# Eight result slots instead of four in the expert loop, with ScalarE's slot from a register

**Trace summary.** The page is one execution under the profiler, slowest core; times in us unless marked ns, Lnnn a source line. Parts: engine busy times, 40 slices in busy tenths (PEclk is TensorE's granted clock), DMA queues, the critical chain, the costliest instruction groups (busy, mean ns, idle before and its releaser), DMA issues.

```text
span 753.8 us, 24103 instructions
## 1 busy us (share of the span) xinstructions
PE 704.4 (93%) x3618; PEld 579.3 (77%) x3619; DVE 566.0 (75%) x1357; ACT 433.8 (58%) x1047; POOL 377.3 (50%) x298
## 2 busy tenths in 40 slices
PE   7999989988679699999999999999999999999994
PEld 5466555555579599998988998898898889888893
DVE  4678878887766488878777878777888788867772
ACT  1765655643226366656666666665666666655652
POOL 2006777777775534445454454435543454444454
PEclk9999999999569999999999999999999999999997
DMA  8998787798888999999999999999999999999995
GB/s 291 352 362 281 280 287 301 273 313 285 305 283 223 216 217 240 226 225 245 214 210 244 225 222 226 214 242 219 247 237 256 208 241 239 244 230 216 206 154 80
DMA packets 176579, 184.29 MB, mean 244 GB/s; under 512 B 36992, under 2 KB 128896, under 8 KB 176544
## 3 DMA queue, kind: packets, MB, share of 16 engines
q0 software_dynamic: 30976, 73.48, 42.8%
q1 hardware_dynamic: 120848, 72.29, 36.8%
q10 hardware_dynamic: 24720, 38.15, 15.5%
HBM read 92.25 MB, written 91.60 MB: 244 GB/s over the span
## 4 chain that ended last, share of the span: by engine, by line
SPq 31%; PE 21%; issue 17%; DMA 13%; POOL 9%; ACT 3%; DVE 2%; DVEq 1%; ACTq 1%; POOLq 0%
SPq L323 17%; POOL x_sorted L544 9%; SPq L328 5%; SPq L471 4%; PE bank L1585 4%; PE bank L1575 4%; PE bank L1576 4%; DMA x_all<-x_sorted 3%; DMA x_sorted<-xn_kept,slots 3%; SPq L416 3%; DMA ctx_all<-in_ctx_dram 2%; DMA out_dram<-ctx_all,x_all 2%; PE bank L1547 2%; DMA x_sorted<-pad_rows 1%; PE bank L1550 1%
## 5 line engine op out<-in xcount | busy, mean ns | idle before, releaser
L613 POOL DMA_INDIRECT out_dram<-ctx_all,x_all x144 | 240.2, 1668 | 272.8 <-issue 141.4
L1575 PE MATMUL bank<-gu_hi,xT_hi 128*128 x576 | 196.4, 341 | 7.9 <-ACT xT_hi L823 6.7
L1576 PE MATMUL bank<-gu_lo,xT_hi 128*128 x576 | 196.5, 341 | 0.0
L836 ACT ACTIVATE ctx_all<-bank 128x512 f32<-128x512 f32 x144 | 85.9, 596 | 115.9 <-issue 83.5
L544 POOL DMA_INDIRECT x_sorted<-xn_kept,slots x96 | 101.4, 1056 | 88.5 <-DMA x_sorted<-pad_rows 55.6
L1585 PE MATMUL bank<-gu_hi,xT_lo 128*128 x576 | 138.5, 363 | 0.0
L1575 PEld LDWEIGHTS bank<-gu_hi,xT_hi 128*128 128x128 f32 x576 | 109.7, 190 | 17.5 <-issue 11.3
L1208 DVE SCALAR_TENSOR_TENSOR probT<-probT,x_all,bank 128x192 f32<-128x192 f32 x144 | 59.4, 413 | 82.4 <-ACT probT L841 77.7
L1576 PEld LDWEIGHTS bank<-gu_lo,xT_hi 128*128 128x128 f32 x576 | 109.9, 191 | 5.3
L1193 DVE STREAM_TRANSPOSE x_all<-x_all 128x512 f32<-128x512 f32 x146 | 103.8, 711 | 11.5 <-DMA x_all<-x_sorted 7.1
L1198 DVE TENSOR_TENSOR xT_lo<-x_all,xT_hi 128x512 fp32r<-128x512 f32 x146 | 100.0, 685 | 2.2 <-ACT xT_hi L823 1.9
(11 more groups left out here) (225 smaller groups left out, 1094.6 us busy)
## 6 DMA issues: line engine op xcount, KB each, us to landing
x_all<-x_sorted SPq DMA_DIRECT2D x580, 64.0 KB
gu_raw<-in_w_gate_up_dram ACTq DMA_DIRECT2D x28, 768.0 KB
down_raw<-in_w_down_dram ACTq DMA_DIRECT2D x28, 512.0 KB
x_sorted<-pad_rows SPq DMA_DIRECT2D x1, 8720.0 KB, 32.1
x_sorted<-pad_rows SPq DMA_DIRECT2D x8, 545.0 KB, 8.9
x_all<-in_x_dram SPq DMA_DIRECT2D x8, 512.0 KB, 4.9
ctx_all<-in_ctx_dram SPq DMA_DIRECT2D x8, 512.0 KB, 6.4
out_dram<-x_all SPq DMA_DIRECT2D x8, 512.0 KB, 5.9
```

The lines of the kernel that those rows point to most:

```text
L613: pool.indirect_dma_start(out=out, out_offset=bass.IndirectOffsetOnAxis(ap=xw[:, k, E:E + 1].bitcast(I32), axis=0), in_=y_sb[:, i, :], in_ ...
L836: act_e.activation(y_sb[:, i, :], bank[6 + i % 2][:], ACT.Copy).then_inc(S["y_evac"], 1)
L1575: pe.matmul(out_gu, xT_hi[:, s, c * P:(c + 1) * P], gate_up(gu_hi, c), start=(c == 0), stop=False)
L1576: pe.matmul(out_gu, xT_hi[:, s, c * P:(c + 1) * P], gate_up(gu_lo, c), start=False, stop=False)
```

**Timings so far.**

| | value |
|---|---|
| median of three runs | 755.56 us |
| the profiled execution's own time | 755.64 us |
| its span in the trace | 753.8 us |
| mean granted TensorE clock | 0.974 of full speed |
| TensorE busy | 704.4 us (93%) |
| VectorE busy | 566.0 us (75%) |
| ScalarE busy | 433.8 us (58%) |
| GpSimd busy | 377.3 us (50%) |
| L613, the adds to `out`: GpSimd | 144 of 1668 ns |
| L836, ScalarE copies y to its slot | 144 of 596 ns |
| packets of the software queue / of two hardware queues | 42.8% / 36.8% and 15.5% of 16 DMA engines |

**Task.**

```python
def _L0_ffn_ref(x, gate_w, w_gate, w_up, w_down):
    TOP_K = 8
    B, S, H = x.shape                  # 8, 256, 512; E = 32, I = 192
    xt = x.reshape(-1, H)
    routing_weights = jax.nn.softmax((xt @ gate_w.T).astype(jnp.float32), axis=-1)
    top_w, top_idx = jax.lax.top_k(routing_weights, TOP_K)
    full_w = jnp.zeros_like(routing_weights).at[rows, top_idx].set(top_w)
    full_w = full_w / jnp.clip(full_w.sum(axis=-1, keepdims=True), 1e-09, None)
    g = jax.nn.silu(jnp.einsum('th,ehi->eti', xt, w_gate))
    u = jnp.einsum('th,ehi->eti', xt, w_up)
    y = jnp.einsum('eti,eih->eth', g * u, w_down)
    out = jnp.einsum('eth,te->th', y, full_w)
    return out.reshape(B, S, H)

x = x + xattn(_layernorm(x), ctx_2048, ...)
x = x + _L0_ffn_ref(_layernorm(x), gate_w, w_gate, w_up, w_down)
```

**Modification.**

`y_sb` has eight slots in `ctx_all`, which is free by then. ScalarE's loop has a body of four tiles, so that the slot of a tile is `4 * half + k`, where `half` is the parity of the group; it is put in a register. Tile t has slot (t + 2) mod 8. Each of the four semaphores now serves two slots: `evac_y` waits for the add from its slot eight tiles earlier, GpSimd waits before each add until the one four tiles earlier has landed, so that a semaphore never counts two adds at once, and SyncE waits, before it loads gates and row numbers into one of 16 blocks, until the add that used that block has landed. ScalarE's loop has its first twelve tiles, instead of eight, outside.

```diff
@@ -115,7 +115,7 @@
 
         last_rows = prob[:].rearrange("p a t -> p (a t)")[:, 0:U * RW].rearrange("p (u w) -> p u w", u=U)
 
-        y_sb = ctx_all[:, 0:4, :]
+        y_sb = ctx_all[:, 0:8, :]
         xg = x_all[:, 0:4, :]
         xb = x_all[:, SLOTS:SLOTS + 2, :]
         xw_rows = x_all[:, SLOTS + 2:SLOTS + 4, :].rearrange("p a f -> p (a f)")[:, 0:BLOCKS * (E + 1)]
@@ -292,12 +292,12 @@
                         step(eight, k)
             return turns
 
-        def run_quarters(eng, turns, step):
-
-
-            for k in range(SLOTS):
+        def run_quarters(eng, turns, step, first=SLOTS // 4):
+
+
+            for k in range(4 * first):
                 step(k // 4, k % 4)
-            with eng.Fori(SLOTS // 4, LEAST // 4) as q:
+            with eng.Fori(first, LEAST // 4) as q:
                 for k in range(4):
                     step(q, k)
             with eng.Fori(LEAST // 4, NT // 4) as q:
@@ -355,6 +355,10 @@
             eng.wait_ge(S["tables_ready"], 1)
             turns = load_turns(eng)
             wait_apart(eng, passed, *((added[i], 16 * turns) for i in range(4)))
+
+        def y_slot(j):
+
+            return (j + 2) % 8
 
         def gu_half(w, h):
 
@@ -485,6 +489,8 @@
                     load_xw(sp, rows, i, k)
                     return
                 load_x_part(sp, rows, i, range(HC))
+                if not is_before(eight, k, BLOCKS):
+                    wait_apart(sp, "sp_passed", (added[i], 16 * (SLOTS // 4 * eight + k // 4 - BLOCKS // 4 + 1)))
                 block = (SLOTS * eight + k) % BLOCKS if type(eight) is int else SLOTS * sp.snap((eight + k // SLOTS) & 1, min_val=0, max_val=1) + k % SLOTS
                 load_xw(sp, rows, i, block)
 
@@ -603,6 +609,8 @@
 
                     wait_apart(pool, "pool_passed", *((added[n], 16 * q + 16 * (n < i)) for n in range(4)))
 
+                wait_apart(pool, "pool_passed", (added[i], 16 * q))
+
                 if type(sixteen) is int and k < FIXED:
                     others_added()
                 else:
@@ -611,7 +619,7 @@
                         others_added()
                 wait_apart(pool, "pool_passed", (S["y_evac"], j + 1))
                 pool.indirect_dma_start(out=out, out_offset=bass.IndirectOffsetOnAxis(ap=xw[:, k, E:E + 1].bitcast(I32), axis=0),
-                                        in_=y_sb[:, i, :], in_offset=None, compute_op=ALU.add).then_inc(added[i], 16)
+                                        in_=y_sb[:, y_slot(k), :], in_offset=None, compute_op=ALU.add).then_inc(added[i], 16)
 
             turns = load_turns(pool)
             add_tile(0, 0)
@@ -768,6 +776,8 @@
 
             code_reg, row_reg, column_reg, need_reg = (act_e.alloc_register(n) for n in ("early_code", "x_row", "column", "columns_needed"))
 
+            slot_reg, half_reg = act_e.alloc_register("y_slot"), act_e.alloc_register("y_half")
+
             def load_shared(k):
 
                 row = early_row(act_e, k, "act_passed", row_reg, code_reg, column_reg, need_reg)
@@ -828,12 +838,18 @@
                 act_e.activation(aA_hi[:, o, :], bank[4 + o][:, 0:P], ACT.Copy)
                 act_e.activation(aB[0:I2, o, :], bank[4 + o][0:I2, P:2 * P], ACT.Copy).then_inc(S["aT_hi_ready"], 1)
 
-            def evac_y(j, i, used):
+            def evac_y(j, k, half, used):
 
                 act_e.wait_ge(S["y_done"], j + 1)
                 if used is not None:
-                    act_e.wait_ge(added[i], used)
-                act_e.activation(y_sb[:, i, :], bank[6 + i % 2][:], ACT.Copy).then_inc(S["y_evac"], 1)
+                    act_e.wait_ge(added[(k - 2) % 4], used)
+                slot = 4 * half + k
+                if type(half) is not int:
+                    act_e.reg_alu(slot_reg, half, 4, ALU.mult)
+                    if k:
+                        act_e.reg_alu(slot_reg, slot_reg, k, ALU.add)
+                    slot = act_e.snap(slot_reg, min_val=0, max_val=7)
+                act_e.activation(y_sb[:, bass.ds(slot, 1), :].rearrange("p a h -> p (a h)"), bank[6 + k % 2][:], ACT.Copy).then_inc(S["y_evac"], 1)
 
             def gate(j, s):
 
@@ -854,7 +870,8 @@
                 split_down_hi(read_bits(act_e, down_due_reg, due_reg, 7, 63, E), j)
                 load_coming_gu(read_bits(act_e, gu_raw_due_reg, due_reg, 0, 1, 1))
                 load_coming_down(read_bits(act_e, down_raw_due_reg, due_reg, 1, 63, E))
-                evac_y(j - 2, (k - 2) % 4, None if tile_is_before(q, k, 6) else 16 * (q + (k - 6) // 4 + 1))
+                evac_y(j - 2, k, q % 2 if type(q) is int else act_e.snap(q & 1, min_val=0, max_val=1),
+                       None if tile_is_before(q, k, 10) else 16 * (q - 1 - (k < 2)))
 
             act_e.reg_mov(gu_done_reg, 4)
             act_e.reg_mov(down_done_reg, 2)
@@ -880,11 +897,14 @@
             xT_hi_part(3, 1)
 
             act_e.wait_ge(S["tables_ready"], 1)
-            run_quarters(act_e, turns, ffn)
+            run_quarters(act_e, turns, ffn, 3)
 
             split_act_hi(4 * last + 3, 1)
-            evac_y(4 * last + 2, 2, 16 * last)
-            evac_y(4 * last + 3, 3, 16 * last)
+            act_e.reg_alu(half_reg, last, 1, ALU.add)
+            act_e.reg_alu(half_reg, half_reg, 1, ALU.bitwise_and)
+            last_half = act_e.snap(half_reg, min_val=0, max_val=1)
+            evac_y(4 * last + 2, 0, last_half, 16 * last)
+            evac_y(4 * last + 3, 1, last_half, 16 * last)
             act_e.wait_ge(S["gu_raw_loaded"], 16 * E)
             act_e.wait_ge(S["down_raw_loaded"], 16 * E)
 
```

**Outcome.** The edit cost 1.5% of the run time.

The changed kernel takes 768.16 us (median of 10 runs, 763.36 to 772.24), against 755.83 us for the kernel before (median of 10 runs). The ratio is 1.015, with a 95% interval of 1.011 to 1.019: slower by 1.5%, outside the predicted range and on the other side.

What follows compares the result with a forecast made beforehand. The prediction took TensorE to set the pace in the expert loop. From 755.6 us it took off 8 us and added 2.5 us, about 750; it predicted 750.0 us, range 745.5 to 756.0.

Steps and rivals of the forecast that it cites:

- The step that failed first: SyncE and GpSimd: one semaphore wait with its increment each, named among the additions but given no time of its own.
- The sum's 1.5 us: ScalarE: additions mostly slack because it waits 55.5 us for TensorE, except where weights are split; estimated cost 1.5 us.
- the prediction's first sentence: Expert loop: TensorE sets the pace, issuing 56 or 57 matmuls in an undisturbed 10 us.
- The second failed step: Loop start, 240 to 270 us: eight slots shorten ScalarE's waits for adds, taking out 7 of about 9 us lost.
- the predicted one: Whole kernel: 8 us gained and 2.5 us added, taking 755.6 us to about 750 us.
- The stated risk: DMA share 1.01 to 1.10 in the disturbed stretch: part of the gain may return as late x tiles, 1 us.
- The strongest way to the other side: ScalarE's operations delay the gate 0.1 us in some 90 weight-splitting tiles, busy DMA engines cancel the start's gain; about 760 us.
- those outside the hole at 1 us: ScalarE's other waits for adds in the loop: they seldom reach TensorE, so 1 us more gained.

**Why the prediction was wrong.**

The main cause of the slowdown is one semaphore wait with its increment, in the queue of SyncE, once per tile. Put alone into the kernel before, where it is always met at once, it took the time from 756.3 to 768.4 us (1.015, interval 1.010 to 1.020), all of what the change costs (1.015, 1.011 to 1.019). Put in twice, it made 776.6 us. With the change complete but for this wait, which 32 blocks for the gates make unnecessary, the kernel took 756.2 us.

The step that failed first was the price of this wait. The prediction named it ("one semaphore wait with its increment each on GpSimd and SyncE") and then asked only whether ScalarE has slack for its own additions. The sum's 1.5 us were for ScalarE, and SyncE got nothing; measured, its wait cost 12 us. Behind this stands the prediction's first sentence, that TensorE sets the pace in the loop. SyncE's queue, which loads the x tiles, set it: in the trace of the kernel before it waited only 4.3 us out of 490 us for a free buffer, so it had hardly any slack. A tile took it 3.60 us on average; with the wait alone it took 3.73 us. At 0.13 us each 128 tiles make 17 us, and 12 us of it reached the time; where the rest was absorbed was not followed.

The page of the profile hides this. It gives no busy time for SyncE, since issuing DMAs is not counted, and from 300 to 700 us TensorE was busy 98% of the time. The sign that was there is SyncE's own list of waits, nearly empty. The chain that ended last gave 31% to SyncE's queue, more than to any engine, but that share is a weak sign: it was 20% in the kernel with the bare wait, which is slower, and 5% in the one with ScalarE's slot register alone, which is as fast as the kernel before. TensorE's 98% was not evidence of slack elsewhere, as its overlapping spans hide small gaps. Its rate shows them: from 300 to 700 us it issued 2105 matmuls before and 2038 after, 3.2% fewer, while its busy time fell by only 1.8%.

The second failed step was that filling the hole at 250 to 270 us is worth 7 of 9 us (the hole is the stretch in which TensorE lacks some 50 matmuls, since ScalarE waits for a slot of the result). The reading of the hole was right as far as it went: ScalarE waited up to 5.4 us for adds. But the x tiles were due at the same moment. With eight slots and without SyncE's wait the kernel gained nothing (756.2 us; 0.999, 0.997 to 1.002): its chain of waits from 240 to 300 us lies mostly in SyncE's queue, and VectorE waited there four times for an x tile, 5.3 us. With one of the four quarter loads of each x tile left out, which gives SyncE slack, the two kernels took 750.9 us without the change and 744.3 us with it. There the 40 us from 240 us on hold 223 matmuls instead of 165. So the mechanism of the slots was right once the second limit was away. That the net gain of 6.6 us lies near the predicted one is in part luck: in these two traces the start brings some 10 us, not 7, and from 300 to 700 us the change takes some 7 us back (2126 matmuls against 2166), for a cause that is not shown.

The stated risk, late x tiles at 1 us, pointed to the right symptom but took it from the load of the DMA engines. The DMA share from 300 to 700 us was 1.02 before and 1.00 after, and the kernels with the bare wait add no traffic, so a busier set of DMA engines is not what made them slower.

The strongest way to the other side was that ScalarE's register operations delay the gate, with a time of about 760 us (its own terms, 9 us more and the gain at the start lost, come to about 764 us). It is not what happened. With ScalarE's part alone the kernel took 756.3 us (0.999, 0.996 to 1.002), though the time before the evictions that the profile calls issue rose from 83 to about 110 us. So ScalarE had the slack that the prediction gave it, as long as SyncE sets the pace; whether it has it where SyncE does not was not tested.

One reading was weaker than it looked. The prediction took all ten waits before evictions that the profile puts down to an add for late adds, and valued those outside the hole at 1 us. With eight slots and 32 blocks the trace still names the add as the releaser of 32 such waits, none over 1.7 us, though each needs only an add from eight tiles back. They are as long as those that the profile leaves to issue (up to 1.8 us), so the releaser of such a short wait is probably only the last of several events. Of the ten only three, of 5.4, 5.3 and 3.0 us, are clearly longer than that.

GpSimd's own new wait was not tried alone. The kernel with 32 blocks contains it and is as fast as the kernel before, but a small cost could hide there behind a small gain of the slots.

**What to carry to other kernels.**

Before putting a wait, an increment or a register operation on an engine that issues DMAs, look at that engine's own list of waits: if it waits for next to nothing, it may be the pace, whatever the busy table says. Here 0.13 us more per tile cost 12 us. A wait that is always met is not free there. And before crediting the removal of a stall, ask what would have been ready at that moment: check when the other inputs of the same tile arrive, since two limits can end together and removing one then gives nothing.

**What the runs showed of the hardware.**

- A met semaphore wait with its increment and a threshold in a register took 0.13 us of SyncE's queue per tile on the mean (0.47 us between two loads instead of 0.34 us), and 0.18 us in tiles with like register operations around it (0.55 us instead of 0.37 us); a second such pair behind it took 0.08 us (0.55 us on the mean).
- SyncE's issues of loads with the row in a register follow each other at 0.51 us (646.39 after 645.88), of which 0.33 us is the issue itself.
- Where the chain of waits ran over the landing of an x tile, this took 6.70 us (from 662.39 us on) and 8.45 us (from 264.24 us on) in the kernel after, 10.73 us once in the kernel before (from 592.29 us on), and 11.42 us once with 32 blocks (from 328.02 us on).
- TensorE came back at half clock after one wait of 3.66 us (534.61 us in the kernel after: its first matmuls at 0.32 us apart, against 0.17 to 0.18 us; granted clock 0.50 from 535 to 540 us). Runs of the changed kernel spread from 763 to 772 us; whether such a single wait is the difference was not tested.
